# Order of the positive and negative halves of the first two chunks of a group, in a four-layer graph attention kernel

### What is the reference?

```python
Wh = x @ W
e = leaky_relu((Wh @ a1)[:, None] + (Wh @ a2)[None, :], slope)
attention = softmax(where(adj > 0, e, -big), axis=1)
x = layernorm(x + elu(attention @ Wh))     # four times
```

### Which lines change?

In the layers behind the first one, the halves of chunks 0 and 1 of each group run as positive 0, positive 1, negative 0, negative 1, on VectorE and on TensorE; they ran as positive 0, negative 0, positive 1, negative 1. All other chunks, and the first layer, keep their order. On VectorE the place of chunk 0's negative edges moves into the turn of chunk 1, behind the second piece of the combining; the pieces stay where they were. The count of edges for which `steps` waits is worked out from the new list.

```diff
-HALVES = {first: [(c, part) for c in range(NC) for part in range(2) if part == 0 or c not in WHOLE[first]]
-          for first in (True, False)}
+CHUNK_HALVES = {True: [[(c, 0), (c, 1)] for c in range(NC)],
+                False: [[(0, 0)], [(1, 0), (0, 1), (1, 1)]] + [[(c, 0), (c, 1)] for c in range(2, NC)]}
+HALVES = {first: [(c, part) for halves in CHUNK_HALVES[first] for c, part in halves
+                  if part == 0 or c not in WHOLE[first]] for first in (True, False)}
...
-            return halves_before(l, first, 0) + turn // NC * len(here) + sum(n <= turn % NC for n, _ in here)
+            return halves_before(l, first, 0) + (turn // NC * len(here) + 1
+                                                   + max(n for n, half in enumerate(here) if half[0] == turn % NC))
...
-                        for part in range(2):
-                            products(l, g, c, first, part)
+                        for n, part in CHUNK_HALVES[first][c]:
+                            products(l, g, n, first, part)
...
                         positive_edges(l, g, c, first, more[-1:])
                         if not (first and g == 0):
                             finish(l, g, c - 0.5, first, soon)
-                        negative_edges(l, g, c, first)
+                        for n, part in CHUNK_HALVES[first][c]:
+                            if part == 1:
+                                negative_edges(l, g, n, first)
```

### Where does the old version spend its time?

The page is one execution under the profiler, slowest core; times in us unless marked ns, Lnnn a source line. Parts: engine busy times, 40 slices in busy tenths (PEclk is TensorE's granted clock), DMA queues, the critical chain, the costliest instruction groups (busy, mean ns, idle before and its releaser), DMA issues.

```text
span 710.2 us, 20499 instructions
## 1 busy us (share of the span) xinstructions
PE 594.7 (84%) x8864; PEld 564.7 (80%) x8864; DVE 588.6 (83%) x1158; ACT 597.2 (84%) x700; POOL 52.8 (7%) x22
## 2 busy tenths in 40 slices
PE   5579879799897889989796898989796898989890
PEld 4579778689886879889696897979696897989880
DVE  4899999999879778797879779797879779898863
ACT  3878976878897999798798999897798999898950
POOL 0000030030100102010000102010000101020100
PEclk9699999999999999999999999999999999999996
DMA  9999999988320010101001010101001010100000
GB/s 300 389 408 408 408 390 410 406 306 291 120 62 1 2 33 2 32 2 32 2 2 32 2 31 2 32 3 32 1 2 32 1 32 2 47 2 18 1 17 17
DMA packets 40973, 76.51 MB, mean 108 GB/s; under 512 B 23088, under 2 KB 23088, under 8 KB 40880
## 3 DMA queue, kind: packets, MB, share of 16 engines
q1 hardware_dynamic: 40560, 75.13, 29.3%
q10 hardware_dynamic: 320, 0.05, 0.0%
HBM read 74.07 MB, written 1.09 MB: 106 GB/s over the span
## 4 chain that ended last, share of the span: by engine, by line
DVE 32%; PE 29%; ACT 20%; issue 10%; DMA 3%; POOL 3%; SPq 1%; another core or an unknown queue 0%; POOLq 0%; DVEq 0%; ACTq 0%
PE ps L1041 24%; ACT steps L1134 17%; DVE mask L1297 7%; DVE edges L1466 6%; DVE edges L1477 6%; DVE sums L621 3%; DMA mask<-in_adjT_dram 3%; POOL small L681 3%; PE ps L1055 2%; PE ps L1088 2%; DVE small L658 1%; DVE sums L655 1%; DVE steps L1434 1%; DVE sums L637 1%; DVE sums L631 1%
## 5 line engine op out<-in xcount | busy, mean ns | idle before, releaser
L1041 PE MATMUL ps<-vals,edges 128*128 128x130 f16 x8192 | 532.4, 223 | 73.1 <-DVE edges L1466 32.4
L1041 PEld LDWEIGHTS ps<-vals,edges 128*128 128x128 fp8e4 x8192 | 502.5, 98 | 94.6 <-DVE edges L1466 28.6
L1134 ACT ACTIVATE steps<-srow,cols 128x1024 fp8e4<-128x1024 f32 x488 | 520.7, 1140 | 22.1 <-DVE edges L1477 20.9
L1466 DVE SCALAR_TENSOR_TENSOR edges<-steps,mask 128x512 uint32<-128x512 uint32 x256 | 175.6, 686 | 36.7 <-PE ps L1041 30.2
L1477 DVE TENSOR_TENSOR edges<-steps,mask 128x512 uint32<-128x512 uint32 x240 | 164.6, 686 | 13.6 <-PE ps L1041 12.6
L681 POOL TENSOR_TENSOR small<-small,halfneg 128x8 f32<-128x8 f32 x16 | 52.1, 3258 | 647.5 <-DVE small L674 647.5
L1297 DVE TENSOR_SCALAR mask<-mask 128x1024 uint8<-128x1024 int32 x82 | 55.3, 686 | 2.5 <-DMA mask<-in_adjT_dram 2.3
L621 DVE SCALAR_TENSOR_TENSOR sums<-ps,cols,sums 128x130 f32<-128x130 f32 x128 | 36.8, 344 | 20.3 <-ACT sums L609 12.5
L609 ACT COPY sums<-ps 128x390 f32<-128x390 f32 (+1 forms) x48 | 18.6, 452 | 31.3 <-PE ps L1041 29.5
L1297 DVE TENSOR_SCALAR mask<-stage 128x1024 uint8<-128x1024 int32 x46 | 31.2, 687 | 4.6 <-issue 2.4
L1038 PE MATMUL ps<-vals,mask 128*128 128x130 f16 x256 | 32.7, 224 | 0.0
(11 more groups left out here) (84 smaller groups left out, 253.0 us busy)
## 6 DMA issues: line engine op xcount, KB each, us to landing
mask<-in_adjT_dram SPq DMA_DIRECT2D x82, 512.0 KB, 8.9
stage<-in_adjT_dram SPq DMA_DIRECT2D x46, 512.0 KB, 7.4
srow<-row_scratch SPq DMA_DIRECT2D x11, 512.0 KB
x<-in_x_dram SPq DMA_DIRECT2D x4, 256.0 KB, 4.5
out_dram<-x SPq DMA_DIRECT2D x8, 128.0 KB, 2.5
row_scratch<-proj SPq DMA_DIRECT2D x11, 4.0 KB
wall<-in_W_dram SPq DMA_DIRECT2D x4, 16.0 KB, 8.2
srow<-in_a_dram SPq DMA_DIRECT2D x3, 0.5 KB, 6.6
```

The source lines that it names most:

```text
L1041: last = nc.tensor.matmul(sums, lhs, vals[:, t, part::2, :], start=t == 0 and b % 3 == 0, stop=t == NB - 1, skip_group_check=True)
L1134: last = nc.scalar.activation(m.steps[:, c % TRING, u, :], m.srow[:, g % 2, :], ACT.Relu, scale=-K, bias=d_column(g, last_layer)[:, t:t + ...
L1466: nc.vector.scalar_tensor_tensor(edges32[:, slot(g, c, 0, first)], steps32[:, tslot], EDGE_WORD, mask, ALU.bitwise_xor, ALU.bitwise_and).t ...
```

### How long did it take before?

| what | before |
|---|---|
| time, median of 3 runs | 708.98 us (705.46 to 709.05) |
| profiled execution: its time, its span | 712.1 us, 710.2 us |
| PE busy | 594.7 us (84%) |
| DVE busy | 588.6 us (83%) |
| ACT busy | 597.2 us (84%) |
| chain that ended last | DVE 32%, PE 29%, ACT 20%, issue 10% |
| products (line 1041) | 8192, 532.4 us busy |
| steps on ACT (line 1134) | 488, 520.7 us busy |
| positive edges (line 1466), negative edges (line 1477) | 256 and 240, 686 ns each |
| combining (line 621) | 128, 344 ns each |

### What was predicted before the run?

VectorE was taken to bound the kernel behind each boundary's first combining: 12 boundaries x 0.6 us = 7.2 us at most, less about 1.7 us, gives +5.5 us on 708.98 us. Forecast 714.5 us, range 707.5 to 718.5.

### What happened to the run time?

Run time went up by 0.84%.

The changed kernel takes 714.97 us (median of 7 runs, 710.88 to 715.30), the kernel before 707.71 us (7 runs, 705.46 to 710.36). The ratio is 1.0084, with a 95% interval of 1.0055 to 1.0112: slower by 0.84%, or 5.9 us of 707.71 (3.9 to 7.9). Ratios compare fast runs only.

What follows compares the result with a forecast made beforehand.

Steps and rivals of the forecast that it cites:

- The pace behind a boundary: Near 460 us: VectorE sets the pace, running without a shown gap from its first combining at 460.21 past 472.85.
- The price: One edge operation moves from VectorE's idle time to behind the first combining: 0.6 us at each of 12 boundaries, 7.2 us at most.
- The gain for TensorE: At the boundary, 16 products (about 0.97 us) fill TensorE's wait for sums; it would lose that anyway waiting for edges.
- ScalarE's wait for the quotient of the finished group: In groups with the early epilogue, ScalarE waits for VectorE's quotient, 2.58 us at 504.26, so it is delayed too.
- the discount: About 1.7 us taken off 7.2 us for boundaries where ScalarE's steps bind instead, leaving +5.5 us.
- The explanation by ScalarE's later wait: Follow-up theory, no chance given: ScalarE's steps of chunk 4 cost because they now wait for a later edge.

### Why was the prediction right?

The main cause is that one edge operation of VectorE left the idle time ahead of the first combining of a finished group's sums and joined the work that VectorE must finish behind it. With that move alone, and the order on TensorE untouched, the kernel took 1.0086 of the time before; the whole change took 1.0084. Seven of the twelve stretches from one group boundary to the next, counted from first combining to first combining, are paced by VectorE and free of late starts in every trace; over these the move alone cost 4.40 us and the whole change 4.32 us.

- The pace behind a boundary was said to be VectorE's, from the first combining on. It was at most boundaries: near 460 us the positive edges of chunk 4 began 13.25 us behind the first combining instead of 12.64 us, and those seven stretches grew by 0.60 to 0.70 us each.
- The price was put at 0.6 us a boundary, the distance from one edge operation to the next. Measured where it is cleanest, over the second and the third group of layer 3: 35.14 against 34.53 us and 35.13 against 34.53 us. The Trainium skill, "VectorE: DVE Perf Modes", section "The TRN2 errata — SBUF-src ops pay a fixed extra latency per instruction", gives 691 ns for an fp32 tensor_tensor of 512 elements; the mean of the edge operations in this trace, uint32, is 686 ns, so the length agrees. What a moved one costs is less, as the next one starts 0.60 us after it.
- The gain for TensorE, products to fill its wait for the sums, was said not to last. The wait for the sums fell from 17.7 to 2.1 us as the change intends, and the wait for edges rose from 15.8 to 37.5 us. With TensorE's new order kept but two edge operations made ahead of the combining, layer 3's second group took 34.54 us against 34.53: the order by itself was worth nothing there. Over the seven stretches 0.81 us of the 4.32 stayed. Over the whole kernel that version ran at 0.9974 (0.9931 to 1.0017), so a small gain stays possible.
- ScalarE's wait for the quotient of the finished group was said to put ScalarE back too. At the boundary near 504 us it grew from 2.58 to 3.12 us, and behind the boundaries into the first groups of layers 2 and 3 from 0.59 to 1.19 us; at one boundary with a late start, into layer 1's last group, it fell from 3.10 to 1.80 us.
- The step that was not borne out is the discount: 12 boundaries at 0.6 us, 7.2 us, were cut by about 1.7 us for boundaries where ScalarE's steps bind, and no row was given for the 1.7. The traces show one such boundary, into layer 3's last group. VectorE waited there for ScalarE's exponential behind ten `steps` operations, that wait shrank from 1.90 to 1.29 us, and the stretch stayed at 36.80 against 36.79 us. That is 0.6 us, not 1.7. A second boundary, into layer 1's first group, cost nothing for a reason that the sum did not have: VectorE had no idle time ahead of the first combining, which simply started 0.57 us earlier, and the next boundary came at 261.56 against 261.52 us. Three more boundaries are too irregular to be read from one trace. That the total of 5.5 us came near the 5.9 us of the ratio is in part luck: the interval of 3.9 to 7.9 us holds the undiscounted 7.2 us as well.

The explanation by ScalarE's later wait falls too. With the negative edges of chunk 0 moved behind the first piece of the combining and TensorE's order as before, the `steps` operations at the boundary into layer 3's second group ran in one go, as in the kernel before, and that group still took 35.13 us against 34.53. Pulled the other way, with three edge operations ahead of the first combining, the kernel took 0.9950 (0.9904 to 0.9996) of the time before.

### What carries over to other kernels?

When two engines wait for each other at a stage boundary, ask which of them has no slack behind it; here, reordering to fill the other's wait only moved that wait. Before moving an operation of the engine without slack, look at each boundary for what stands on both sides. One taken out of its idle time cost its full distance to the next operation (here 0.6 us); it cost nothing where that engine had no idle time ahead, or where it waited for a third engine behind. One put into idle time gave 0.3 to 0.5 us back at each of the seven regular stretches, until the idle time was used up. A wait that shrinks in the profile, here from 17.7 to 2.1 us, proves nothing until the waits behind it are looked at, and even their sum is not the time: the distance from one boundary to the next is.

### What was not expected of the hardware?

Executions of one and the same kernel spread widely, 708.93 to 719.31 us for the kernel before. Each kernel has one trace, so what spreads its executions is not shown, but the traces differ from each other in a few stretches in which the first combining begins late. The latest start is in the kernel that differs from the one before only in that VectorE makes the negative edges of chunk 0 behind the first piece of the combining:

```profile
298.79 4.59 PE L1041 MATMUL ps<-vals,edges 128*128 128x130 f16 x77
...
301.06 1.15 ACT L609 COPY sums<-ps 128x390 f32<-128x390 f32 x3 [2.22 <-PE ps L1041]
...
305.63 0.87 DVE L621 SCALAR_TENSOR_TENSOR sums<-ps,cols,sums 128x130 f32<-128x130 f32 x3 [5.20 <-remote]
...
307.16 0.83 PE L1041 MATMUL ps<-vals,edges 128*128 128x130 f16 x6 [3.78 <-DVE edges L1477]
```

The copies of ScalarE ended at 302.21 and the recorded products at 303.38, yet the combining that waits for both began at 305.63; the releaser has no name in the profile. The kernel before has such a late start at 498.37 (2.89 us of idle time). What holds it back was not tried and stays open. The 4.32 us of the seven regular stretches are there without it; what the three irregular ones add to the difference cannot be read from single traces.

The granted clock fell in this gap. The view by stretches of the same kernel, from the 3.78 us in which TensorE stood still to the products behind it (us, busy time and count of PE, PEld, DVE, ACT, POOL, granted clock, DMA share, GB/s):

```profile
304.00:305.00 1.00, 0.00 (x0) 0.00 (x0) 0.00 (x0) 1.00 (x2) 0.00 (x0) 1.00 0.00 0
305.00:306.00 1.00, 0.00 (x0) 0.00 (x0) 0.37 (x2) 0.33 (x1) 0.00 (x0) 0.69 0.00 0
306.00:307.00 1.00, 0.00 (x0) 0.00 (x0) 1.00 (x3) 0.00 (x0) 0.00 (x0) 0.50 0.00 0
310.00:312.00 2.00, 1.71 (x17) 1.67 (x17) 1.89 (x5) 2.00 (x3) 0.00 (x0) 0.50 0.00 0
```

It went from 1.00 to 0.50, that is from 2.4 to 1.2 GHz, and stayed there when the products went on. The Trainium skill, "TensorE: Matmul & The Clock Gate", section "What's actually happening", states that the gate knows these two levels alone; the trace agrees, if the 0.69 is the mean of a stretch that holds the fall. The last group of layer 3 took 36.79 us at a mean clock of 0.95 in the kernel before, and 35.20 and 35.02 us at 1.00 in the two kernels that make the positive edges of chunk 1 ahead of the combining; the 128 products behind TensorE's wait for edges took 9.14 us in the first against 7.54 us in the other two. TensorE had stood still for 2.59 us ahead of them in the kernel before, where the clock then fell, and for 2.59 and 3.02 us in the other two, where it did not. Whether the earlier edges or that execution kept the clock up was not tried.
